# First attention: values of two steps and the sums of their pair in one group of matmuls

### What is the reference?

```python
xn = _layernorm(x)
Q = (xn @ W_q).reshape(b, s, 16, 32).transpose(0, 2, 1, 3)
K = (xn @ W_k).reshape(b, s, 4, 32).transpose(0, 2, 1, 3)
V = (xn @ W_v).reshape(b, s, 4, 32).transpose(0, 2, 1, 3)
Qr, Kr = rope(Q), rope(jnp.tile(K, (1, 4, 1, 1)))
scores = jnp.einsum('bhqd,bhkd->bhqk', Qr, Kr) / 32 ** 0.5
weights = jax.nn.softmax(scores, axis=-1)
out = jnp.einsum('bhqk,bhkd->bhqd', weights, V_rep)
x = x + out.transpose(0, 2, 1, 3).reshape(b, s, d) @ W_o + ...   # the feed-forward part is added too
```

### What does the change do?

The main loop of TensorE goes by pairs of steps. Values of the two steps of the last pair and the sums of the pair before it stand together; then come the scores and peaks of the pair, singly in turn. GpSimd writes the pair's sum over the odd tile instead of the even one, after the values of both steps. The output projection of an earlier group of turns is spread over the four pairs of one turn, one product between two scores. VectorE's maxima, inversions and additions and the waits of ScalarE follow the new order, and GpSimd normalises ahead of the last pair of a turn instead of behind it.

```diff
 def pair(V, s):                                   # gpsimd
-    wait(pool, S["valued"], V * QB + s)
-    pool.tensor_tensor(probs[:, even, half, :], probs[:, even, half, :], probs[:, odd, half, :],
+    wait(pool, S["valued"], V * QB + s + 1)
+    pool.tensor_tensor(probs[:, odd, half, :], probs[:, even, half, :], probs[:, odd, half, :],
...
+def project_part(cc, q, k):                       # tensor
+    if k == 0:
+        wait(pe, S["max"], SUBS * LEAD + 4 * ((cc + 1) * QT0 + 1) * QB // 2 + 4 * q + 1)
+    mm = pe.matmul(bank[:, 0, :], oT[:, (KD * cc + k) % (KD + 1), q * P:(q + 1) * P], wo[:, k, :],
+                   start=(k == 0), stop=(k == KD - 1))
+    if k == KD - 1:
+        mm.then_inc(S["y"], 1)
...
+for j in range(2):
+    score(0, 0, j)
+for M in range(MATES):                            # tensor, 64 pairs
...
+    if M:
+        values((2 * M - 2) // QB, (2 * M - 2) % QB)
+        values((2 * M - 1) // QB, (2 * M - 1) % QB)
+    if M > 1:
+        sums(M - 2)
+    score(V, s, 2)
+    peaks(n)
+    score(V, s, 3)
...
+    score(V, s + 1, 0)
+    peaks(n + 1)
...
+    for k in range(KD):
+        if projects:
+            project_part(cc - 1, s // 2, k)
+        if k:
+            score(V, s + 1, k)
+        if k == 2 and not projects:
+            peaks(n + 2)
...
+    if projects:
+        wait(pe, S["added"], (cc - 1) * SUBS + s // 2 + 1)
+        peaks(n + 2)
+    peaks(n + 3)
+    if M + 1 < MATES:
+        score((2 * M + 2) // QB, (2 * M + 2) % QB, 0)
+        score((2 * M + 2) // QB, (2 * M + 2) % QB, 1)
...
+for M in range(MATES):                            # vector
...
+    for m in range(4):
+        if m == 2 and cc and V % QT0 == 1:
+            add(cc - 1, s // 2, 0)
+        maximum(n + m)
+        if m in (0, 2) and V:
+            part = (2 * M + m // 2) % QB - 4
+            if 0 <= part < SUBS:
+                invert(V - 1, part)
...
 def exponent(V, s, j):                            # scalar
-    if j == 0:
-        wait(act, S["weighed"], (V * QB + s) // 2 - 1)
-        if s % 2:
-            wait(act, S["valued"], V * QB + s - BUFS + 1)
+    M = (V * QB + s) // 2
+    if s % 2 == 0 and j % 2 == 0:
+        wait(act, S["paired"], 2 * (M - 2) + 1 + j // 2)
+    if s % 2 and j == 0:
+        wait(act, S["weighed"], M - 1)
```

More of the change, by code:

```diff
@@ L411, in heads0 @@
     RING = 4
-    FLAT = (TURNS * QB * 2 - LEAD * SUBS) // 2
+    MATES = TURNS * QB // 2
+    FLAT = -(-(SLOTS0 - LEAD * SUBS) // 4)
     with ExitStack() as ctx:
@@ L532, in _ @@
                     for s in range(1, QB, 2):
+                        if V and s == QB - 1:
+                            norm(V - 1)
                         pair(V, s)
@@ L538, in _ @@
                                 mix(16 * j + n)
-                        if V and s == QB - 1:
-                            norm(V - 1)
                 norm(TURNS - 1)
@@ L579, in values, with sums @@
                     mm.then_inc(S["valued"], 1)
[L581 to L584, removed]
+                def sums(M):
+                    V, s = 2 * M // QB, 2 * M % QB + 1
+                    wait(pe, S["paired"], 2 * M + 2)
+                    if s == 1:
                         wait(pe, S["d_taken"], V)
@@ L587, in sums @@
                         mm = pe.matmul(bank[HD0 * j:HD0 * (j + 1), 7, :], ones[:, 0:HD0],
-                                       probs[:, s % BUFS, j, :], start=(s == 0), stop=(s == QB - 2),
+                                       probs[:, s % BUFS, j, :], start=(s == 1), stop=(s == QB - 1),
                                        skip_group_check=True)
                     mm.then_inc(S["weighed"], 1)
+                def project_part(cc, q, k):
[5 more added lines that the diff above has]
+                        mm.then_inc(S["y"], 1)
                 def project(cc, q, to):
@@ L612, in _ @@
                     peaks(n)
-                for V in range(TURNS):
+                for j in range(2):
+                    score(0, 0, j)
+                for M in range(MATES):
+                    V, s = divmod(2 * M, QB)
                     cc = V // QT0
[L615 to L622, removed]
-                        if projects:
[L624 to L638, removed]
@@ new lines, in _ @@
+                    n = 4 * M + LEAD * SUBS
+                    projects = cc and V % QT0 == 1
+                    flattens = range(4 * (M - FLAT), 4 * (M - FLAT) + 4) if 0 <= M - FLAT < HT0 // 4 else range(0)
+                    if M:
[5 more added lines that the diff above has]
+                    peaks(n)
@@ new lines, in _ @@
+                    score(V, s, 3)
+                    for k in flattens[:2]:
+                        flatten(k)
+                    score(V, s + 1, 0)
+                    peaks(n + 1)
+                    if projects and s == 0:
+                        wait(pe, env["p0"]["wo"], 16)
+                        wait(pe, S["normed"], KD * cc)
+                    for k in range(KD):
+                        if projects:
+                            project_part(cc - 1, s // 2, k)
[3 more added lines that the diff above has]
+                            peaks(n + 2)
@@ L639, in _ @@
+                    for k in flattens[2:]:
+                        flatten(k)
+                    if projects:
[5 more added lines that the diff above has]
+                        score((2 * M + 2) // QB, (2 * M + 2) % QB, 1)
+                values(TURNS - 1, QB - 2)
                 values(TURNS - 1, QB - 1)
-                sums(TURNS * QB // 2 - 1)
+                sums(MATES - 2)
@@ L641, in _ @@
+                sums(MATES - 1)
                 wait(pe, F["flat"], HT0)
@@ L676, in _ @@
                     maximum(n)
-                for V in range(TURNS):
+                for M in range(MATES):
+                    V, s = divmod(2 * M, QB)
                     cc = V // QT0
[L679 to L690, removed]
+                    n = 4 * M + LEAD * SUBS
+                    for m in range(4):
[6 more added lines that the diff above has]
+                                invert(V - 1, part)
+                        if 0 <= M - FLAT < HT0 // 4:
+                            flattened(4 * (M - FLAT) + m)
                 for part in range(SUBS):
```

### What does the profiler show before the change?

How to read it: one execution, slowest core, us unless ns; L and a number is a source line. 1 busy time by engine, 2 the same in 40 slices (tenths; PEclk the granted TensorE clock), 3 DMA queues, 4 the chain that set the end, 5 groups by cost and what they waited for, 6 DMA issues and landing times. The chain is left out here.

```text
span 2605.7 us, 36054 instructions
## 1 busy us (share of the span) xinstructions
PE 2483.5 (95%) x12212; PEld 1703.2 (65%) x12212; DVE 1731.8 (66%) x3817; ACT 1108.3 (43%) x2817; POOL 1030.3 (40%) x825
## 2 busy tenths in 40 slices
PE   7899999999799999998989999889999799999999
PEld 3344444444488888887767777667777556667887
DVE  6677676765355555556559999769999623335887
ACT  2246555555333333232327777627777521111111
POOL 1359787876311111110027766525454310002442
PEclk9979999999899999999999999999999999999999
DMA  6632222213300000000212100010000098873111
GB/s 206 219 55 42 51 48 42 42 21 114 121 17 16 16 16 16 16 1 25 97 59 76 35 30 13 17 52 14 17 18 1 21 347 297 297 264 95 49 25 65
DMA packets 170392, 193.65 MB, mean 74 GB/s; under 512 B 85630, under 2 KB 115326, under 8 KB 169840
## 3 DMA queue, kind: packets, MB, share of 16 engines
q1 hardware_dynamic: 158704, 178.90, 22.0%
q0 software_dynamic: 11520, 12.64, 1.5%
HBM read 161.95 MB, written 54.53 MB: 83 GB/s over the span
## 5 line engine op out<-in xcount | busy, mean ns | idle before, releaser
L704 ACT ACTIVATE probs<-bank 128x512 f32<-128x512 f32 x512 | 277.8, 595 | 244.4 <-PE bank L567 242.9
L654 DVE TENSOR_REDUCE neg<-bank 128x1 fp32r<-128x1024 f32 x256 | 300.9, 1214 | 121.3 <-PE bank L557 121.3
L495 POOL TENSOR_TENSOR probs<-probs 128x1024 f32<-128x1024 f32 x128 | 302.8, 2388 | 136.7 <-PE bank L576 136.2
L1662 POOL TENSOR_SCALAR mix<-mix,sm 128x256 f32<-128x256 f32 (+1 forms) x256 | 232.5, 919 | 177.7 <-DVE sm L1554 177.5
L1603 ACT ACTIVATE ms<-ms,sm 128x256 f32<-128x256 f32 (+1 forms) x512 | 247.6, 486 | 123.5 <-DVE sm L1525 122.6
L884 POOL TENSOR_TENSOR up_lo<-up_raw,up_hi 128x1024 fp32r<-128x1024 f32 x16 | 46.2, 2907 | 389.9 <-ACT up_hi L872 389.9
L1525 DVE CUSTOM_DVE_ANT_0 ms<-bank,misc 128x256 f32<-128x256 f32 (+1 forms) x512 | 184.8, 399 | 5.5 <-PE bank L1441 3.0
L567 PE MATMUL bank<-q_parts,k_parts 97*128 97x512 f32 x512 | 187.5, 445 | 0.7 <-ACT probs L704 0.7
L567 PEld LDWEIGHTS bank<-q_parts,k_parts 97*128 97x128 f32 x512 | 86.8, 189 | 146.3 <-ACT probs L704 84.4
L557 PE MATMUL bank<-k_parts,q_parts 96*128 96x512 f32 x512 | 153.7, 421 | 7.4 <-DVE neg L654 5.5
L1909 POOL TENSOR_TENSOR up_lo<-up_raw,up_hi 128x1024 fp32r<-128x1024 f32 x11 | 26.2, 2385 | 331.5 <-ACT up_hi L1878 331.5
(11 more groups left out here) (227 smaller groups left out, 5848.9 us busy)
## 6 DMA issues: line engine op xcount, KB each, us to landing
ewg<-in_L_ffn_Wg_dram SPq DMA_DIRECT2D x32, 704.0 KB, 7.0
ewu<-in_L_ffn_Wu_dram SPq DMA_DIRECT2D x32, 704.0 KB, 8.4
ewd<-in_L_ffn_Wd_dram SPq DMA_DIRECT2D x32, 512.0 KB, 5.3
q_parts<-qk_dram SPq DMA_DIRECT2D x48, 256.0 KB, 4.2
w_dram<-w_parts SPq DMA_DIRECT2D x16, 512.0 KB, 3.5
up_raw<-in_L_ffn_W_dram SPq DMA_DIRECT2D x16, 512.0 KB, 4.0
ewd<-in_L_ffn_Wd_dram SPq DMA_DIRECT2D x32, 192.0 KB, 6.1
qk_dram<-qk_hi SPq DMA_DIRECT2D x20, 256.0 KB, 2.2
```

The lines of the kernel that those rows point to most:

```text
L495: pool.tensor_tensor(probs[:, even, half, :], probs[:, even, half, :], probs[:, odd, half, :], ALU.add).then_inc(S["paired"], 1)
L654: dve.tensor_reduce(neg[:, U % HPT, q:q + 1], bank[:, 2 * (n % 2):2 * (n % 2) + 2, :], AX.XY, ALU.max, negate=True).then_inc(S["max"], 1)
L704: act.activation(probs[:, s % BUFS, j, :], bank[:, 4 + j % 2, :], ACT.Exp, scale=scale).then_inc(S["exps"], 1)
L1662: pool.tensor_scalar(mix[:, p % 2, h, 0:w], mix[:, p % 2, h, 0:w], sm[:, p % 3, 8 + h:9 + h], None, ALU.mult).then_inc(S["probs"], 1)
```

### How fast was the old version?

| | |
|---|---|
| time, median of 3 runs (lowest, highest) | 2609.0 us (2607.73, 2610.96) |
| span of the profiled execution | 2605.7 us |
| TensorE matmuls, busy | 2483.5 us (95%) |
| VectorE busy | 1731.8 us (66%) |
| ScalarE busy | 1108.3 us (43%) |
| GpSimd busy | 1030.3 us (40%) |
| TensorE busy from 200 to 250 us | 50.00 us, granted clock 1.00 |

### What was predicted before the run?

The prediction took TensorE to set the pace before the change. It summed +19 us (reciprocals), +6 us (projecting turns) and -10 to +5 us (plain pairs) to about +17 us on 2609 us: 2626 us, range 2597 to 2643 us.

### Did it help?

The kernel now needs 1.3% more time.

The changed kernel took 2642.19 us (median of 4 runs, 2641.11 to 2643.75) against 2608.36 us (median of 4 runs of the kernel before, one more than in the table above): ratio 1.0129, 95% interval 1.0117 to 1.0141, so about 34 us slower. Its profiled execution spans 2639.3 us, and the mean granted clock of TensorE is 0.984 in both profiles.

The account below looks back on a forecast made before the run.

Parts of the forecast that it names:

- TensorE sets the pace before, without a gap: First attention, kernel before: TensorE's groups of matmuls follow one another without a gap, a pair of steps repeating every 7.06 us.
- One merged group of values and sums saves time: TensorE, each pair: merged group near 2.75 us instead of 2.84 us, one restart of scores less; together 0.2 us a pair.
- A reciprocal between the first and the second maximum of a pair holds up its fourth peaks: VectorE, two of four pairs each turn: a 939 ns reciprocal delays fourth peaks about 0.9 us; 21 pairs, about +19 us.
- Exponentials eat most of the saving, and plain pairs, those without a reciprocal, stay near 7.1 us: Stretch of scores and peaks: six exponentials of about 0.54 us eat most of the saving; plain pairs give -10 to +5 us.
- In the projecting turns the third peaks wait for the addition: Projecting turns: third peaks wait for the addition after the last product, one score covering; some 0.5 us times 12, +6 us.

### Why was the prediction right in direction and too small?

The main cause of the 34 us that the change costs: it gathers the eight scores of a pair of steps and the four peaks, the scores computed the other way round for their maxima, in one stretch, and there TensorE waits for exponentials on ScalarE and maxima on VectorE; a reciprocal between two maxima makes some of these waits longer. With the exponentials and the maxima halved and the reciprocals moved behind the second and fourth maxima, the kernel took 2588.83 us instead of 2642.19 us, and a pair 6.78 us instead of 7.41 or 8.13 us, with the same matmuls in the same order.

- **TensorE sets the pace before, without a gap: the trace agrees in the main.** Outside the projecting turns, those that also carry the output projection, all pairs but three took 7.06 to 7.20 us; these three took about 7.8 us, each with a wait of 0.6 to 0.7 us for GpSimd.
- **One merged group of values and sums saves time: right.** The forecast was 2.75 us instead of 2.84 us, and 0.2 us a pair together with one restart of the scores less. Two groups of 1.85 and 0.99 us became one of 2.71 us, 0.13 us less; the restart was not measured by itself. With the exponentials and maxima halved, the pair fell to 6.78 us, 0.28 us below the 7.06 us of before. The kernel before was not run with these halves, so this does not tell how much of the 0.28 us the order gives and how much the lighter work.
- **A reciprocal between the first and the second maximum of a pair holds up its fourth peaks: right, and somewhat smaller.** The forecast was 0.9 us in 21 pairs, +19 us. The pairs with reciprocals took 8.13 us and the others 7.42 us, so 0.71 us, +15 us. The fourth peaks started 4.30 us after the first score instead of 3.49 us, which is 0.81 us later, and behind them the last score no longer had to wait for its exponential, which gave 0.09 us back (1.12 us to the next group instead of 1.21 us). With the reciprocals alone moved behind the second and fourth maxima, those pairs fell to 7.42 us and the kernel to 2629.35 us.
- **Exponentials eat most of the saving, and plain pairs, those without a reciprocal, stay near 7.1 us: the wait is right, its size is wrong.** The forecast was -10 to +5 us over the stage; the trace shows 7.41 to 7.50 us a pair, 0.36 us more than before, and over 45 pairs +16 us. Exponentials were put at 0.54 us each, half of the 1.09 us that two queued ones took. But 1.09 us runs from the first start to the second end: each lasted 0.60 us, and they started 0.50 us apart. In the long stretch six took 3.68 us, with starts alternately 0.70 and 0.50 us apart, as each had to wait for its score and every score for the exponential two before it. ScalarE gets only two exponentials (1.09 us) for the 2.71 us of the merged group and then stands idle, so the other six have to pass in the stretch.
- **A second chain was missed.** The forecast counted the chain of peaks and maxima only where a reciprocal lengthens it. In plain pairs it is nearly as long as the chain of scores and exponentials: the fourth peaks waited 0.22 us for a maximum there. With the exponentials halved and the reciprocals moved, pairs still took 7.33 us; with the maxima halved and the reciprocals moved, 7.42 us; with both halved, 6.78 us. Neither chain's cut frees much while the other stands.
- **In the projecting turns the third peaks wait for the addition: the wait is there, the net cost is half.** They do wait for the addition, 12 times and 6.6 us in all, as forecast (+6 us). But a turn's four pairs went only from 45.6 to 46.5 us, +3 us in all, so about half of the wait was made good by something else; which part of the spread projection did that was not tried. These pairs, too, wait in part for maxima: with the maxima halved and the reciprocals moved, they fell from 11.6 to 11.2 us.

The forecast was 2626 us, and 2642.19 us stands 0.8 us below the upper edge of its range of 2597 to 2643 us. Its sum does not follow from its own terms: +19, +6 and -10 to +5 us give +15 to +30 us, so +17 us takes -8 us for the plain pairs, while 7.1 us against 7.06 us would be about +2 us. What the traces show is 15 + 3 + 16 = 34 us. The reciprocals and the projection were put 7 us too high in all, and the -8 us of the plain pairs 24 us too low; that the first error made up for a part of the second was luck.

What is not shown is whether a third bank for scores would remove the chain through ScalarE with full work. All eight banks are in use (four for peaks, two for scores, one each for values and sums), and it was not tried. The Trainium skill, page "Perfetto Trace Analysis", section "Optimization Strategy", says that a gap which repeats for a stretch on the engine that should be saturated can mean too little SBUF or PSUM for the next tile. The traces fit that: the waits return in every pair, at 243.23, 244.42 and 245.53 us in one of them, each for a bank that ScalarE or VectorE still had to read.

### What carries over to other kernels?

Merging short groups on the leading engine to save its changeovers also takes from the engines behind it the time in which they worked alongside; count how much of their work is queued when the long group starts, and whether the rest fits into what remains. With two buffers between engines, price a stretch by the whole loop of producer, latency and consumer, not by the consumer's pace when its work is queued. When two chains are about equally long, cut them together before concluding that neither matters.

### What was not expected of the hardware?

Two queued exponentials of 512 columns started 0.50 us apart although each lasted 0.60 us; where scores and exponentials took turns over two banks, the starts were alternately 0.50 and 0.70 us apart. Half the columns took 382 ns each on average instead of 596 ns. Maxima over half the elements took 684 ns instead of 1207 ns. So halving an exponential took a third off it and not a half.
